# A two-part tile table, a reordered state-space loop and seven shared units behind the routed tiles

**Trace summary.** One profiled execution on the slowest core, in us unless ns is written; L12 is line 12 of the kernel. 1 busy time (PEld: TensorE's weight loads), 2 busy tenths in 40 slices (PEclk: granted clock), 3 DMA queues, 4 the chain that ended last, 5 costly groups with the idle time before them and its releaser, 6 DMA issues.

```text
span 208.8 us, 5098 instructions
## 1 busy us (share of the span) xinstructions
PE 170.1 (81%) x1372; PEld 127.9 (61%) x1372; DVE 142.6 (68%) x580; ACT 109.9 (53%) x297; POOL 122.5 (59%) x164
## 2 busy tenths in 40 slices
PE   0542766679949999999991499999999999998993
PEld 0221554566535445544430399999999999993582
DVE  2999999999997755789303287667776777630073
ACT  2290523456724553344331078888888888875200
POOL 3535357866447884878776007677777777775000
PEclk9999999996987999999997579999999999999999
DMA  6938992001002121011331222222222223100683
GB/s 193 342 123 248 357 394 106 25 27 30 27 25 67 63 78 38 16 51 51 91 99 53 57 48 65 74 76 76 71 76 80 67 57 87 42 28 9 202 284 117
DMA packets 22528, 20.98 MB, mean 100 GB/s; under 512 B 3112, under 2 KB 17756, under 8 KB 22514
## 3 DMA queue, kind: packets, MB, share of 16 engines
q1 hardware_dynamic: 17568, 14.76, 23.3%
q0 software_dynamic: 2272, 4.24, 6.3%
q10 hardware_dynamic: 2674, 1.83, 2.8%
HBM read 13.87 MB, written 6.35 MB: 97 GB/s over the span
## 4 chain that ended last, share of the span: by engine, by line
PE 38%; POOL 24%; DVE 14%; issue 14%; DMA 7%; SPq 1%; POOLq 0%; ACT 0%; DVEq 0%
POOL expert_rows L407 15%; PE psY L1222 9%; PE psG L1222 9%; POOL gd L372 3%; PE psU L1209 2%; PE psU L1210 2%; PE psU L1208 2%; DMA w_raw<-expert_results 2%; POOL rstd L378 2%; DVE stats L651 2%; DMA expert_results<-pq,to_row 1%; DMA fst<-in_first 1%; POOL rows L383 1%; PE psT L1194 1%; DMA expert_rows<-rows,pos 1%
## 5 line engine op out<-in xcount | busy, mean ns | idle before, releaser
L460 POOL DMA_INDIRECT expert_results<-pq,to_row x39 | 38.5, 986 | 21.7 <-issue 11.3
L407 POOL DMA_INDIRECT expert_rows<-rows,pos x32 | 35.9, 1121 | 10.5 <-issue 8.8
L522 ACT ACTIVATE hs<-psU,par 128x512 f32<-128x512 f32 x32 | 21.8, 687 | 23.1 <-PE psU L1087 23.0
L583 ACT ACTIVATE hs<-psU,b_now 128x128 f32<-128x128 f32 x80 | 22.8, 368 | 14.8 <-PE psU L1210 14.6
L972 DVE COPY gs<-w1hl 128x1024 f16 x39 | 18.1, 463 | 10.5 <-issue 9.5
L1222 PE MATMUL psY<-gd,hs 128*128 128x128 f32 x160 | 22.2, 282 | 0.0
L1103 PE MATMUL psY<-hs,w_raw 128*128 128x512 f32 x42 | 21.6, 604 | 0.0
L1222 PE MATMUL psG<-gd,hs 128*128 128x128 f32 x152 | 21.0, 282 | 0.0
L981 DVE COPY gd<-w_raw 128x512 f32 x39 | 18.5, 475 | 2.0 <-PE psG L1222 1.0
L1222 PEld LDWEIGHTS psY<-gd,hs 128*128 128x128 f32 x160 | 19.4, 192 | 0.0
L1222 PEld LDWEIGHTS psG<-gd,hs 128*128 128x128 f32 x152 | 18.5, 192 | 0.0
(11 more groups left out here) (228 smaller groups left out, 458.4 us busy)
## 6 DMA issues: line engine op xcount, KB each, us to landing
w_raw<-in_w SPq DMA_DIRECT2D x20, 256.0 KB, 6.6
xg<-expert_rows SPq DMA_DIRECT2D x39, 65.0 KB, 1.8
mtab<-modulation SPq DMA_DIRECT2D x8, 256.0 KB, 5.8
w_raw<-expert_results SPq DMA_DIRECT2D x8, 256.0 KB, 4.7
x_sb<-in_x SPq DMA_DIRECT2D x4, 256.0 KB, 5.9
rows<-rows SPq DMA_DIRECT2D x8, 128.0 KB, 2.2
out<-w_raw ACTq DMA_DIRECT2D x8, 128.0 KB, 1.9
expert_results<-pq,to_row POOLq DMA_INDIRECT x39
```

Of the source, the lines that this page charges most:

```text
L407: g.indirect_dma_start(rows_dram, bass.IndirectOffsetOnAxis(ap=pos[:, n:n + 1], axis=0), rows[:, i, k, :], None).then_inc(s_sent, 16)
L460: g.indirect_dma_start(back_dram, bass.IndirectOffsetOnAxis(ap=to_row[:, n:n + 1], axis=0), yg[:, n, :], None, bounds_check=T * TOPK - 1, ...
L522: s.activation(hs[:, u % 4, :], sharedU[u % 2][:], ACT.Gelu, bias=p_("b1")[:, r:r + 1], scale=1.0 / WSCALE).then_inc(act_done, 1)
L583: last = s.activation(hs[:, n, ch * P:ch * P + P], routedU[n][:, ch * P:ch * P + P], ACT.Gelu, bias=b1_now[:, n, ch:ch + 1], scale=1.0 / W ...
```

**Starting point.**

| what | value |
|---|---|
| time, median of three runs | 210.72 us |
| time of the profiled execution | 210.69 us |
| its span | 208.8 us |
| PE / DVE / ACT / POOL busy share | 81% / 68% / 53% / 59% |
| PE idle between the last shared unit and the first routed tile | 7.50 us |
| PE busy in 118.0 to 187.5 us (routed tiles) | 69.50 of 69.50 us |
| PE busy in 55 to 62 us | 4.08 of 7.00 us |
| first `rstd` of the second norm in the loop, on POOL, starts at | 28.30 us |
| the same of the next five sequences | 33.39, 38.77, 44.08, 49.38, 54.69 us |
| PE's wait for the read-back ahead of the first final sum (196.41 us) | 0.51 us |
| last PE instruction of the final sums, start and length | 204.80, 0.46 us |

**Computes.**

```python
h = _layernorm(x, axis=-1) * (1 + ca) + sa
x = x + ga * _L0_attn_ref(h, A_real, A_imag, B, C)   # h_t = a_disc * h_{t-1} + B_disc @ u_t;  y_t = Re(C @ h_t)
h = _layernorm(x, axis=-1) * (1 + cb) + sb
x = x + gb * _L0_ffn_ref(h, rW, rb, W1, b1, W2, b2, sW1, sb1, sW2, sb2)

# _L0_ffn_ref, xf = the 2048 tokens:
sh = _gelu(jnp.einsum('td,sdh->sth', xf, sW1) + sb1[:, None, :])
shared = (jnp.einsum('sth,shd->std', sh, sW2) + sb2[:, None, :]).mean(axis=0)
topk_vals, topk_idx = jax.lax.top_k(xf @ rW + rb, 2)
topk_probs = jax.nn.softmax(topk_vals, axis=-1)
w = jnp.sum(topk_probs[:, :, None] * onehot, axis=1)
h = _gelu(jnp.einsum('td,edh->eth', xf, W1) + b1[:, None, :])
moe = jnp.einsum('te,etd->td', w, jnp.einsum('eth,ehd->etd', h, W2) + b2[:, None, :])
return shared + moe
```

**Patch.** Four things change. The tile table is computed in two parts: the first 16 tiles from the counts of the first three parts of the tokens, only full tiles being taken, and the rest from all counts. The queue of SyncE writes the ends of the regions and then fetches the first 16 tiles once three parts are sent; the fourth is waited for ahead of tile 16. The state-space loop has another order on GpSimd and VectorE, with a wait of `demodulate` for `h2`. ScalarE's casts of the routed weights (`weights_high`) and VectorE's halves of them (`weights_low`) come later. Seven shared units instead of five stand behind the routed tiles.

```diff
-BEHIND = HC + 1
+BEHIND = HC + 3
+EARLY_PARTS = PARTS - 1
+EARLY = 16
@@ SyncE
-            sp.wait_ge(tiles_done, 1)
-            for e in range(NE):
-                end = sp.value_load(end_i[0:1, e:e + 1], min_val=e * RG, max_val=e * RG + T)
-                sp.dma_start(rows_dram[bass.ds(end, P), :], empty[:]).then_inc(s_zero, 16)
-            sp.wait_ge(s_zero, 16 * (NE + 1))
-            sp.wait_ge(s_sent, 16 * NT * TOPK)
...
-            tile_steps(sp, fetch, lambda t: load(mybir.EngineType.SP, tile_i[0:1, bass.ds(t, UNROLL)], UNROLL, NE * RG))
+            end_of_regions()
+            sp.wait_ge(s_sent[0], 16 * EARLY_PARTS * QT * TOPK)
+            fetch_four(0)
+            with sp.Fori(UNROLL, EARLY, UNROLL) as t:
+                fetch_four(t)
+            sp.wait_ge(s_zero, 16 * (NE + 1))
+            sp.wait_ge(s_sent[1], 16 * (PARTS - EARLY_PARTS) * QT * TOPK)
+            with sp.Fori(EARLY, ENTRIES - UNROLL, UNROLL) as t:
+                fetch_four(t)
+            fetch_four(LAST)
@@ GpSimd
             for n in range(BATCH + 2):
+                if DVE_TURNS <= n - 1 < BATCH:
+                    if n >= 3:
+                        pool.wait_ge(h2_done, n - 2)
+                    demodulate(n - 1)
+                if 0 <= n - 3 < POOL_LOW:
+                    low(n - 3)
                 if 0 <= n - 2 < BATCH:
                     inverse_deviation(n - 2)
-                if DVE_TURNS <= n < BATCH:
-                    demodulate(n)
...
-                if 0 <= n - 3 < POOL_LOW:
-                    low(n - 3)
@@ ScalarE
-                if n >= 1 and high_k < NE:
-                    weights_high(high_k)
-                    high_k += 1
...
             for u in range(FRONT_UNITS, BEFORE):
                 gelu(u)
+                if u - FRONT_UNITS < NE:
+                    weights_high(u - FRONT_UNITS)
@@ VectorE, front(b, r)
                     for i in range(TB * r, TB * r + TB):
                         last = v.bn_stats(stats[:, i, :], x2[:, i, :])
-                    seen = note(last)
+                    step(last)
+                    for i in range(TB * r, TB * r + TB):
+                        last = v.bn_aggr(mv2[:, i, :], stats[:, i, :])
+                    step(last)
+                    ts(ve2[:, i2], mv2[:, i2, 1], EPS, None, ALU.add).then_inc(ve2_done, 1)
                 if scan:
...
                     v.tensor_tensor_scan(gs[:, b % 2, 0, :], decay, pq[:, b % 2, 0, :], 0.0, ALU.mult, ALU.add)
-                if rest:
-                    dve.wait_ge(dve_done, seen)
-                    for i in range(TB * r, TB * r + TB):
-                        last = v.bn_aggr(mv2[:, i, :], stats[:, i, :])
-                    step(last)
-                    ts(ve2[:, i2], mv2[:, i2, 1], EPS, None, ALU.add).then_inc(ve2_done, 1)
-                if scan:
                     v.tensor_tensor_scan(gs[:, b % 2, 1, :], decay, pq[:, b % 2, 1, :], 0.0, ALU.mult, ALU.add).then_inc(scan_done, 1)
@@ VectorE, behind the loop
-            for e in range(NE // 2):
-                weights_low(e)
+            tiles(0)
             place(PARTS - 1)
             weights(PARTS - 1)
             split_shares(3)
+            tiles(1)
+            shares_turned(2)
+            for e in range(NE // 2):
+                weights_low(e)
             shared_base(0)
-            tiles()
-            shares_turned(2)
             for e in range(NE // 2, NE):
                 weights_low(e)
```

More of the change, by code:

```diff
@@ L91 @@
 PARAM, N_PARAM = columns(("BT", P), ("CT", P), ("rW", NE), ("b1", NX * HC), ("sb2", NS))
-CONST, N_CONST = columns(("ident", P), ("lower", P), ("row", TOPK * NT), ("region", NE),
+CONST, N_CONST = columns(("ident", P), ("lower", P), ("row", TOPK * NT), ("region", NE + 1),
                          ("expert", NE), ("k128", NT), ("j128", ENTRIES), ("j", ENTRIES))
@@ L145, in program @@
         pos_f, pos = sb("pos_f", [P, NT, TOPK]), sb("pos", [P, NT * TOPK], I32)
-        cnt, tl, tl_k, tl_sum, ones8 = sb("cnt", [P, NE]), sb("tl", [P, NE]), sb("tl_k", [P, NE, NT]), sb("tl_sum", [P, NE]), sb("ones8", [P, NE])
+        cnt, above, ones8 = sb("cnt", [1, 2, NE]), sb("above", [1, NE]), sb("ones8", [1, NE])
+        tl, tl_k = sb("tl", [1, NE]), sb("tl_k", [1, NE, NT])
+        used, tl_sum, taken, origin = sb("used", [1, NE + 1]), sb("tl_sum", [1, NE + 1]), sb("taken", [1, NE + 1]), sb("origin", [1, NE + 1])
         jump, past, past_j = sb("jump", [1, NE]), sb("past", [1, ENTRIES, NE]), sb("past_j", [1, ENTRIES, NE])
@@ L201, in program @@
         dif_done, dif_exp, wgt_done = sem("dif_done"), sem("dif_exp"), sem("wgt_done")
-        s_sent, s_zero = sem("s_sent"), sem("s_zero")
+        s_sent, s_zero = [sem(f"s_sent{n}") for n in range(2)], sem("s_zero")
         s_xg = [sem(f"s_xg{n}") for n in range(UNROLL)]
@@ L246, in program, with left_behind @@
         OUT_LAG, BACK_LAG = 2, 5
+        def left_behind(lag, end):
+            return [j for j, (_, _, last) in enumerate(JOBS[:-2]) if last - 1 + lag >= end]
         def uses(t, k):
@@ L309, in _, with end_of_regions @@
             sp.dma_start(rows_dram[NE * RG:NE * RG + P, :], empty[:]).then_inc(s_zero, 16)
-            sp.wait_ge(tiles_done, 1)
-            for e in range(NE):
-                end = sp.value_load(end_i[0:1, e:e + 1], min_val=e * RG, max_val=e * RG + T)
-                sp.dma_start(rows_dram[bass.ds(end, P), :], empty[:]).then_inc(s_zero, 16)
-            sp.wait_ge(s_zero, 16 * (NE + 1))
-            sp.wait_ge(s_sent, 16 * NT * TOPK)
+            def end_of_regions():
+                sp.wait_ge(tiles_done, 2)
+                for e in range(NE):
+                    end = sp.value_load(end_i[0:1, e:e + 1], min_val=e * RG, max_val=e * RG + T)
+                    sp.dma_start(rows_dram[bass.ds(end, P), :], empty[:]).then_inc(s_zero, 16)
             def fetch(t, k, first_rows):
@@ L323, in fetch, with fetch_four @@
                 sp.dma_start(xg[:, n, :], rows_dram[bass.ds(first_rows[k], P), :]).then_inc(s_xg[n], 16)
-            tile_steps(sp, fetch, lambda t: load(mybir.EngineType.SP, tile_i[0:1, bass.ds(t, UNROLL)], UNROLL, NE * RG))
+            def fetch_four(t):
+                entries = load(mybir.EngineType.SP, tile_i[0:1, bass.ds(t, UNROLL)], UNROLL, NE * RG)
+                for k in range(UNROLL):
+                    fetch(t, k, entries)
+            end_of_regions()
[8 more added lines that the diff above has]
+            fetch_four(LAST)
             bv = back_dram.rearrange("(i p k) d -> p i k d", p=P, k=TOPK)
@@ L356, in _ @@
             g.memset(ones8[:], 1.0)
+            g.memset(used[:], 0.0)
+            g.memset(tl_sum[:, 0:1], 0.0)
             g.memset(empty[:, 0:D], 0)
@@ L407, in dispatch @@
                         g.indirect_dma_start(rows_dram, bass.IndirectOffsetOnAxis(ap=pos[:, n:n + 1], axis=0),
-                                             rows[:, i, k, :], None).then_inc(s_sent, 16)
+                                             rows[:, i, k, :], None).then_inc(s_sent[q >= EARLY_PARTS], 16)
             def shared_low(e):
@@ L548, in _ @@
                 s.activation(w1_raw[:, e, :], w1_raw[:, e, :], ACT.Copy, scale=WSCALE).then_inc(swhi_done, 1)
-            high_k = 0
             for n in range(STEPS):
@@ L569, in _ @@
                 gelu(u)
+                if u - FRONT_UNITS < NE:
+                    weights_high(u - FRONT_UNITS)
                 if (j := job_behind(u, OUT_LAG)) is not None:
                     shared_out(j)
-            shared_out(len(JOBS) - 2)
+            for j in left_behind(OUT_LAG, BEFORE) + [len(JOBS) - 2]:
+                shared_out(j)
             def routed_gelu(t, k):
@@ L811, in place @@
                 dve.wait_ge(rank_done, q + 1)
-                region = c_("region").unsqueeze(1).to_broadcast([P, QT, NE])
-                if q == PARTS - 1:
-                    v.tensor_copy(cnt[:], psV[:, QT * NE:QT * NE + NE])
+                region = c_("region")[:, 0:NE].unsqueeze(1).to_broadcast([P, QT, NE])
+                if q >= EARLY_PARTS - 1:
+                    v.tensor_copy(cnt[:, q - (EARLY_PARTS - 1), :], psV[0:1, QT * NE:QT * NE + NE])
                 tt(slot[:], psV[:, 0:QT * NE].rearrange("p (i e) -> p i e", e=NE), region, ALU.add).then_inc(slot_done, 1)
@@ L819, in place @@
                 v.tensor_copy(pos[:, n2], pos_f[:, i4, :].rearrange("p i k -> p (i k)")).then_inc(pos_done, 1)
[L822 to L825, removed]
-                        cst[0:1, CONST["k128"]].unsqueeze(1).to_broadcast([1, NE, NT]), ALU.is_gt))
[L827 to L841, removed]
@@ new lines, in tiles @@
+            def tiles(phase):
+                first, end = ((0, EARLY), (EARLY, ENTRIES))[phase]
+                some, j_all = end - first, slice(first, end)
+                counted = cnt[:, phase, :]
+                if phase == 0:
+                    step(ts(above[:], counted, 0.5 - P, None, ALU.add))
+                    counted = above[:]
+                else:
```

(49 more changed lines are left out.)

**Estimate beforehand.** GpSimd's 32 indirect sends were taken to set the first tile's fetch, and the routed tiles then to keep TensorE busy without a gap. Terms: -9 - 4.5 + 2.5 = -11, so 199.7 us, 8 times in 10 between 195.5 and 205.

**Outcome.** Faster: a run takes 2.6% less time than it did.

The changed kernel takes 206.13 us (median of four runs, 204.52 to 207.59) against 210.94 us for the kernel before (210.64 to 211.21): ratio 0.974, 95% interval 0.970 to 0.978. A second set, run with the experiments, gave 205.98 us (204.61 to 207.97), ratio 0.978 (0.970 to 0.985). Each set has one run in a slower state (207.59 and 207.97 us), which the ratios leave out and without which the medians are 205.78 and 204.99 us. The forecast was 199.7 us, range 195.5 to 205: the direction held, the size did not.

The account below looks back on a forecast made before the run.

Parts of the forecast that it names:

- The rows come about 9 us earlier, with the 24th send: First tile's fetch: waiting for the 24th send, at 102.94 us, its rows are there at about 106.3, some 9 us earlier.
- the tiles start with their rows: Start of the routed tiles: rows at about 106.3 us, TensorE's work ended at about 107.4, so tiles about 9 us earlier.
- TensorE would be ready as well: TensorE ahead of the first tile: two units of 1.5 us leave, so its work ends at about 107.4 instead of 110.4.
- VectorE having slack for the second table and the later weight halves: VectorE: the second table and later weight halves stand against the gain, but it has slack there; no size given.
- The loop gives 4 to 5 us: State-space loop: some 0.9 us from each 5.3 us step until step 6, 4 us, perhaps 5, shifting sends and units alike.
- The stall itself: State-space loop: the two h instructions take 1.88 us while GpSimd's gd runs beside them, and 0.61 us alone.
- The tail gives back 2.5 us: End of the kernel: the two units, 3.0 us, come behind the tiles, where TensorE waits only 0.5 us; about 2.5 lost.
- The reason for the two units: Ahead of the first tile: moving two units of 1.5 us pitch behind the tiles ends TensorE's work there earlier, 107.4 against 110.4.
- The sum: Whole kernel: -9 for the earlier tiles, -4.5 for the loop, +2.5 for the tail, making -11, so 199.7 us.

**Why the prediction was wrong.**

The forecast was 199.7 us, 11 us less than before, and the kernel came out some 5 us faster (206.13 against 210.94 us).

**The main cause of the outcome.** The routed tiles, which keep TensorE busy to their end, start earlier: in the profiles the first tile's first layer moved from 119.20 to 110.82 us, 8.4 us, and the tail took 2.4 us back, which makes the 6.0 us between the spans. Of the 8.4 us, 3.7 are the early fetch: with the first fetch waiting for all four parts the first layer stood at 114.5 us and the kernel took 208.5 us. The remaining 4.7 us are sends that themselves come earlier: the last one starts at 108.46 us in that run against 113.10 us. Some 2.0 us of these are the loop's (with the old loop back, the first send was at 62.97 instead of 60.98 us and the first layer 2.0 us later). The others are fewer stalls of GpSimd. Before, two sends met VectorE's instructions on the weight halves and took 2.75 and 3.54 us instead of 0.96; in the changed kernel one does, with 2.82 us. This last share is read from the traces, and no run isolates it. The longest such send of the kernel before, and that of the changed kernel:

```profile
96.57 3.54 POOL L407 DMA_INDIRECT expert_rows<-rows,pos  x1 [0.30 <-issue]
```

```profile
94.13 2.82 POOL L432 DMA_INDIRECT expert_rows<-rows,pos  x1 [0.30 <-issue]
```

The shares do not simply add, since the end of TensorE's work ahead of the tiles sets their start too: with five units instead of seven behind the tiles the first layer was 2.6 us later, with the fetch and the loop as in the changed kernel.

**"The rows come about 9 us earlier, with the 24th send".** The size came, by another gate. The fetch is issued at 103.42 instead of 116.07 us, 12.7 us earlier, or 10.7 us without the 2.0 us of the loop. What released it was not the 24th send, which starts at 98.64 us, but the eight region ends that the same queue writes first, from 94.38 to 102.88 us, behind the second table. The prediction had no term for them. They cost nothing here, since TensorE was not ready for the rows: with the 1.9 us from issue to rows that other runs show (105.69 to 107.63 us), these were there at about 105.3 us, an estimate, and TensorE turned them at 107.77 us. That the tiles start with their rows was the step that failed.

**"TensorE would be ready as well", with VectorE having slack for the second table and the later weight halves.** This step failed. The rows were fetched and TensorE was not free for them. In the kernel before, the first layer starts 3.13 us behind the issue of the fetch (116.07 to 119.20 us); in the changed one 7.40 us (103.42 to 110.82 us), 4.3 us more. VectorE was busy 8.47 and 5.90 of 10 us in the two stretches of the kernel before (85 to 95 and 95 to 105 us), but the order of its program is what counts. Its timeline in the changed kernel, behind the second table: four weight halves (L910); `shared_base(0)`, the instructions that read the first turned group of the shared experts and add it to `x` (L898, L905); and at the end the same for a later group:

```profile
93.64 2.48 DVE L910 SCALAR_TENSOR_TENSOR w1hl<-w_raw,w1hl 128x512 f16<-128x512 f32 x4
96.05 0.74 DVE L898 TENSOR_TENSOR sh<-psT,mtab 128x256 f32<-128x256 f32 x2
96.82 0.69 DVE L905 TENSOR_TENSOR x<-x,sh 128x512 f32<-128x512 f32 x1
...
107.97 0.75 DVE L898 TENSOR_TENSOR sh<-psT,mtab 128x256 f32<-128x256 f32 x2 [5.36 <-PE psT L1166]
108.75 0.69 DVE L905 TENSOR_TENSOR x<-x,sh 128x512 f32<-128x512 f32 x1
```

`shared_base(0)` ran from 91.09 us before and from 96.05 us now. It reads the tile `psT` into which TensorE wants to turn the next group, so TensorE stood still for 2.62 us. At the end of the units it waited another 1.55 us for VectorE. There VectorE was not late, it had been idle for 5.36 us: it had to take over the group that TensorE had turned at 107.33 us before the next one could be turned. In the kernel before, this exchange (turn at 109.84 us, `x` done at 111.96 us) fell into the 7.50 us in which TensorE waited for the rows. I had counted VectorE's work and not asked who waits for which instruction of it. With `shared_base(0)` moved ahead of the second table, and nothing else changed, the kernel took 202.5 us, 2.5 to 3.5 us less; both waits were gone, the first layer was 2.1 us earlier, and TensorE waited 2.51 us for the fetch. The fetch was itself 2.3 us later in that run (105.69 us), since the weight halves, now eight in a row, held one send for 6.00 us. So of the 4.3 us, that run gained 2.1 and gave up 2.3 to the fetch: these waits were the largest loss against the forecast, and moving those instructions gets back only half of it.

**"The loop gives 4 to 5 us", some 0.9 us from each step, because `gd` on GpSimd no longer runs beside the two `h` of VectorE.** Right in mechanism for two steps, wrong in size: it gave 2.0 us (the run with the old loop undoes the order of GpSimd and that of VectorE together, so their shares are open). The `rstd` of each sequence on GpSimd in the changed kernel:

```profile
27.69 1.01 POOL L403 TENSOR_TENSOR rstd<-ve,half_pow 128x2 f32<-128x2 f32 x1 [1.91 <-DVE ve L785]
33.07 1.00 POOL L403 TENSOR_TENSOR rstd<-ve,half_pow 128x2 f32<-128x2 f32 x1
38.40 1.01 POOL L403 TENSOR_TENSOR rstd<-ve,half_pow 128x2 f32<-128x2 f32 x1
42.83 1.00 POOL L403 TENSOR_TENSOR rstd<-ve,half_pow 128x2 f32<-128x2 f32 x1
47.31 1.00 POOL L403 TENSOR_TENSOR rstd<-ve,half_pow 128x2 f32<-128x2 f32 x1
53.29 0.74 POOL L403 TENSOR_TENSOR rstd<-ve,half_pow 128x2 f32<-128x2 f32 x1
```

Two steps have the pitch that I had counted on, 4.43 and 4.48 us against 5.3 before. The first two kept 5.38 and 5.33 us, because another instruction of GpSimd, `sw1l`, now stands beside the norm. In the second step:

```profile
34.70 1.70 DVE L804 SCALAR_TENSOR_TENSOR h<-xh,rstd,mtab 128x128 f32<-128x128 f32 x2
35.05 1.20 POOL L438 TENSOR_TENSOR sw1l<-w_raw,sw1h 128x512 f16<-128x512 f32 x1
```

The two `h` take 1.70 us beside `sw1l` and 0.61 to 0.80 us in the other steps. In the first step it is the two `xh` that meet it and take 1.72 us instead of 0.58. The last step is longer than before, 5.98 us: `low` now stands ahead of `rstd` on GpSimd, and `low` waits for ScalarE, which is busy with a table load and two GELUs of the shared units.

```profile
49.17 1.28 ACT L549 ACT_TABLE_LOAD   x1
50.47 0.69 ACT L549 ACTIVATE hs<-psU,par 128x512 f32<-128x512 f32 x1
...
52.14 0.41 ACT L529 ACTIVATE rows<-h 128x256 f16<-128x256 f32 x1
...
52.62 0.70 POOL L408 TENSOR_TENSOR rows<-h,rows 128x256 f16<-128x256 f32 x1 [1.80 <-ACT rows L529]
53.29 0.74 POOL L403 TENSOR_TENSOR rstd<-ve,half_pow 128x2 f32<-128x2 f32 x1
```

I had taken one clean step and multiplied it, without looking at what else sits in the others.

**The stall itself**, `h` at 1.88 us beside `gd` and 0.61 us alone, was read rightly: the two engines take turns. The Trainium skill, "SBUF — State Buffer", section "SBUF: two separate sides", says that VectorE and GpSimd share a pair of ports under an exclusive lock, which a VectorE instruction with two SBUF inputs takes against a GpSimd instruction that reads SBUF. These traces agree: `h`, with two SBUF inputs, went from 0.61 to 1.70 us beside `sw1l`, and `pq` (L776), which reads one of its inputs from PSUM, took 0.68 us with `gd` beside it at 41.09 us and 0.67 us at 26.07 us with GpSimd idle.

**The tail gives back 2.5 us.** Measured 2.4 us, from 17.49 to 19.85 us, of which the two units are 1.8 us (18.07 us with five units behind the tiles). The reason for the two units, 3.0 us off the front, also held (2.6 us in the same profile), which makes them worth nothing measurable on the whole: 206.5 us with five behind, 206.0 with seven.

**The sum.** 13.5 us were forecast ahead of the tiles (9 and 4.5) and 8.4 came. The loop gave 2.5 us less, the fetch without the loop 1.7 us more (10.7 against 9), and TensorE was not ready, 4.3 us: 13.5 - 2.5 + 1.7 - 4.3 = 8.4. The 1.7 us more are luck. The 9 us added the 0.95 us of a send to the 24th and not to the last one: the two start 10.2 us apart before (102.94 and 113.10 us). Less stalling brought the 24th another 2.3 us forward (4.3 us in all, 2.0 of them the loop's), and the region ends took back 1.8 us (103.42 against the 101.6 us that the 24th send would have allowed, an estimate): 10.2 + 2.3 - 1.8 = 10.7. The range ended at 205 us, 1.1 us under the measured median: it had no room for a new wait.

**What to carry to other kernels.**

When the releaser of a long wait is made earlier, look up who becomes the next one, instruction by instruction: here the wait for a DMA of 7.50 us turned into two waits for VectorE, and three small instructions placed 5 us later cost at least as much as the two units at the tail. A busy share of 60 to 85% says nothing on slack where another engine waits for one instruction in the middle of the program.

A gain per step of a pipelined loop holds only for the steps whose neighbours are the same; read the pitch of each step ahead of multiplying.

A transfer that is made to wait for less leaves no earlier than its queue lets it: here eight writes ahead of it in the same queue became its gate; they take 8.5 us and wait for a table from VectorE.

Two changes on two chains that end together are not additive: the early fetch was worth 2.5 to 3.5 us behind one order of VectorE and 10.5 us behind another.

**What the runs showed of the hardware.**

- A row of VectorE instructions can keep GpSimd out as one, and does not always. Eight `scalar_tensor_tensor` back to back (4.88 us, two SBUF inputs each) stretched a single send from 0.96 to 6.00 us, and four of them (2.48 us) stretched one to 2.82 us. But in the changed kernel a row of three ran from 97.42 us beside the sends that start at 97.26 and 98.64 us, and these took 1.08 and 0.96 us:

```profile
97.42 1.94 DVE L910 SCALAR_TENSOR_TENSOR w1hl<-w_raw,w1hl 128x512 f16<-128x512 f32 x3
```

  The section of the Trainium skill named above, "SBUF — State Buffer", says the lock is held for the whole instruction. The sends of 6.00 and 2.82 us outlast single instructions of 0.67 us and fit a lock held through the row; the row of three does not, and what makes the difference is not shown.
- Two profiles of one kernel differ by 3.0 us at the first layer (113.81 us in the first profile, 110.82 us in the second). Of this, 1.6 us are there by the 13th send (84.27 against 82.64 us), behind a stretch in which the granted clock of TensorE was 0.66 in the first and 1.00 in the second (71 to 76 us). The rest comes behind the wait of 2.62 us, which both have: the matmuls then ran at the lower level of 1.2 GHz in the first (granted clock 0.83 on average from 95 to 105 us) and at the full 2.4 GHz in the second (1.00):

```profile
99.27 1.08 PE L1166 MATMUL psT<-cst,yT 128*128 128x128 f32 x4 [2.62 <-DVE x L905]
100.15 0.63 PE L1126 MATMUL psU<-h2T,sw1h 128*128 128x512 f16 x1
```

  The four turns take 1.08 us here and 0.63 us in the second profile. The mean granted clock of a run does not order the times by itself: 0.972 in the runs of 207.59 and 207.97 us, 0.939 in one of 206.97 us. The Trainium skill, "TensorE: Matmul & The Clock Gate", Part 1, says that activity releases the lower clock and that the place where it changes varies from run to run of one kernel; the two profiles agree with the second half of it, the same wait followed by either level.
